# A sweep layer with its two half-batches five steps apart, and the residual added in place

## What was changed

Half 0 runs five steps (`LEAD`) in front of half 1: the loops are cut into stretches, the first with half 0 alone and the last with half 1 alone. The four weight matrices are loaded first, into memory that later holds the residual. ScalarE normalises half 1's batches, VectorE half 0's. The residual is loaded in pieces of half the columns (128 partitions x 64 rows x 32 columns) on ScalarE's queue into four slots and added to `state` in place: the right halves of all batches by GpSimd once the last sweep has passed column 32, then the left halves of half 0 by GpSimd and those of half 1 by VectorE. The output is stored out of `state`.

```diff
--- before.py
+++ after.py
@@ -2136,25 +2136,26 @@
 
     K, PAD = 9, 4
     EDGE = 2
+    LEAD = 5
     HALVES, HB = 2, B // 2
     SWEEPS = [("rows", +1), ("rows", -1), ("cols", +1), ("cols", -1)]
     STEPS = [H - 1, H - 2, W - 1, W - 2]
     with ExitStack() as ctx:
         mem = Names(nc, ctx, "l3")
         state = mem.sbuf("state", [C, B, H, W])
-        wraw = mem.sbuf("wraw", [C, C, K])
-
-
         taps_hi = mem.sbuf("taps_hi", [C, 4, K, C], FP32R)
         taps_lo = mem.sbuf("taps_lo", [C, 4, K, C], FP32R)
         carry_hi = mem.sbuf("carry_hi", [C, HALVES, HB, EDGE + W + EDGE], FP32R)
         carry_lo = mem.sbuf("carry_lo", [C, HALVES, HB, EDGE + W + EDGE], FP32R)
-        xres = mem.sbuf("xres", [C, 2, HW // 2])
+        SLOTS, MID = 4, W // 2
+        xres = mem.sbuf("xres", [C, SLOTS, H, MID])
+        wraws = [xres[:, :, :, :].rearrange("c s h w -> c (s h w)")[:, s * C * K:(s + 1) * C * K].rearrange("c (i k) -> c i k", k=K)
+                 for s in range(4)]
...
         x_loaded = [mem.sem(f"x_loaded{b}") for b in range(B)]
-        w_loaded = mem.sem("w_loaded")
+        w_loaded = [mem.sem(f"w_loaded{s}") for s in range(4)]
         wt_ready = mem.sem("wt_ready")
         wt_copied = mem.sem("wt_copied")
...
-        res_loaded = [mem.sem(f"res_loaded{h}") for h in range(2)]
-        out_ready = mem.sem("out_ready")
-        stored = [mem.sem(f"stored{h}") for h in range(2)]
+        res_loaded = [mem.sem(f"res_loaded{k}") for k in range(SLOTS)]
+        right_added = mem.sem("right_added")
+        left_added = [mem.sem(f"left_added{h}") for h in range(HALVES)]
+        stored = mem.sem("stored")
 
...
+        BEFORE = [0, STEPS[0], STEPS[0] + STEPS[1] + 1, STEPS[0] + STEPS[1] + 1 + STEPS[2]]
+
+        def stretches():
+
+            yield LEAD, [(0, 0, 0)]
+            for s in range(4):
+                yield STEPS[s] - LEAD, [(1, s, 0), (0, s, LEAD)]
+                if s < 3:
+                    yield LEAD, [(1, s, STEPS[s] - LEAD), (0, s + 1, 0)]
+            yield LEAD, [(1, 3, STEPS[3] - LEAD)]
+
+        def residual(p):
+
+            return x_in[p % B].rearrange("c (h w) -> c h w", w=W)[:, :, MID * (p < B):MID * (p < B) + MID]
+
         block = ctx.enter_context(nc.Block())
 
         @block.sync
         def _(sp):
+            for s in range(4):
+                sp.dma_start(wraws[s], w_dirs[s]).then_inc(w_loaded[s], 16)
             for b in range(B):
                 sp.dma_start(state[:, b, :, :].rearrange("c h w -> c (h w)"), x_in[b]).then_inc(x_loaded[b], 16)
-                if b % 2 == 1:
-                    s = b // 2
-                    if s:
-
-                        sp.wait_ge(wt_ready, 3 * s)
-                    sp.dma_start(wraw[:, :, :], w_dirs[s]).then_inc(w_loaded, 16)
-            for t in range(2 * B):
-                b, half = t // 2, t % 2
-                src = x_in[b][:, half * (HW // 2):(half + 1) * (HW // 2)]
-                if t >= 2:
-
-                    sp.wait_ge(stored[t % 2], 16 * (t // 2))
-                sp.dma_start(xres[:, t % 2, :], src).then_inc(res_loaded[t % 2], 16)
-                if t >= 1:
-                    u = t - 1
-                    sp.wait_ge(out_ready, u + 1)
-                    sp.dma_start(out[u // 2][:, (u % 2) * (HW // 2):(u % 2 + 1) * (HW // 2)],
-                                 xres[:, u % 2, :]).then_inc(stored[u % 2], 16)
-            u = 2 * B - 1
-            sp.wait_ge(out_ready, u + 1)
-            sp.dma_start(out[u // 2][:, (u % 2) * (HW // 2):(u % 2 + 1) * (HW // 2)],
-                         xres[:, u % 2, :]).then_inc(stored[u % 2], 16)
-            sp.wait_ge(stored[0], 16 * B)
-            sp.wait_ge(stored[1], 16 * B)
+            for b in range(B):
+                for part in range(2):
+                    if b < HB:
+                        sp.wait_ge(left_added[0], b + 1)
+                    else:
+                        sp.wait_ge(right_added, b + 1)
+                        sp.wait_ge(left_added[1], 2 * (b - HB) + part + 1)
+                    sp.dma_start(out[b][:, part * (HW // 2):(part + 1) * (HW // 2)],
+                                 state[:, b, part * (H // 2):(part + 1) * (H // 2), :].rearrange("c h w -> c (h w)")).then_inc(stored, 16)
+            sp.wait_ge(stored, 32 * B)
 
         @block.tensor
         def _(pe):
             n = 0
             for s in range(4):
-                pe.wait_ge(w_loaded, 16 * (s + 1))
+                pe.wait_ge(w_loaded[s], 16)
...
                     for k in ks:
-                        last = pe.transpose(wt_ps[n % 2][:, (k - k0) * C:(k - k0 + 1) * C], wraw[:, :, k], sh.ident[:, :])
+                        last = pe.transpose(wt_ps[n % 2][:, (k - k0) * C:(k - k0 + 1) * C], wraws[s][:, :, k], sh.ident[:, :])
                     last.then_inc(wt_ready, 1)
                     n += 1
             pe.wait_ge(wt_copied, n)
             order = [PAD] + [k for k in range(K) if k != PAD]
-            done = 0
-            for s, (axis, way) in enumerate(SWEEPS):
-
-                done += axis == "cols" and way > 0
-                with pe.Fori(0, STEPS[s]) as i:
-                    for h in range(HALVES):
-                        passes = [(taps_hi, carry_hi), (taps_lo, carry_hi), (taps_hi, carry_lo)]
-
-                        pe.wait_ge(hi_ready[h], i + (done + 1))
-                        for p, (w, carry) in enumerate(passes):
-                            if p == 2:
-                                pe.wait_ge(lo_ready[h], i + (done + 1))
-                            for j, k in enumerate(order):
-                                off = k - PAD
-                                odd = off % 2
-                                lo, ncol = max(0, -off - odd), W - abs(off) + odd
-                                at = EDGE + lo + off
-                                last = pe.matmul(conv[h][:, 0:HB * W].rearrange("c (b w) -> c b w", b=HB)[:, :, lo:lo + ncol],
-                                                 w[:, s, k, :], carry[:, h, :, at:at + ncol],
-                                                 start=(p == 0 and j == 0), stop=(p == 2 and j == K - 1))
-                        last.then_inc(conv_done[h], 1)
-                done += STEPS[s]
+
+            def convolve(h, s, j):
+                passes = [(taps_hi, carry_hi), (taps_lo, carry_hi), (taps_hi, carry_lo)]
+
+                pe.wait_ge(hi_ready[h], j + (BEFORE[s] + 1))
+                for p, (w, carry) in enumerate(passes):
+                    if p == 2:
+                        pe.wait_ge(lo_ready[h], j + (BEFORE[s] + 1))
+                    for q, k in enumerate(order):
+                        off = k - PAD
+                        odd = off % 2
+                        lo, ncol = max(0, -off - odd), W - abs(off) + odd
+                        at = EDGE + lo + off
+                        last = pe.matmul(conv[h][:, 0:HB * W].rearrange("c (b w) -> c b w", b=HB)[:, :, lo:lo + ncol],
+                                         w[:, s, k, :], carry[:, h, :, at:at + ncol],
+                                         start=(p == 0 and q == 0), stop=(p == 2 and q == K - 1))
+                last.then_inc(conv_done[h], 1)
+
+            for steps, parts in stretches():
+                with pe.Fori(0, steps) as i:
+                    for h, s, first in parts:
+                        convolve(h, s, i + first)
 
         @block.scalar
         def _(act):
@@ -2254,6 +2259,32 @@
                     act.activation(taps_hi[:, s, k0:k0 + nk, :].rearrange("c k o -> c (k o)"), wt_ps[n % 2][:, 0:nk * C],
                                    ACT.Copy).then_inc(taps_hi_ready, 1)
                     n += 1
+            for b in range(HB, B):
+                flat_b = state[:, b, :, :].rearrange("c h w -> c (h w)")
+                act.wait_ge(x_loaded[b], 16)
+                last = act.activation(flat_b, flat_b, ACT.Identity, scale=sh.rstd[:, b:b + 1], bias=sh.shift[:, b:b + 1])
+            last.then_inc(line_ready[1], 1)
+            for p in range(2 * B):
+                if SLOTS <= p < B + SLOTS:
+                    act.wait_ge(right_added, p + 1 - SLOTS)
+                elif p >= B + SLOTS:
+                    act.wait_ge(left_added[0], p + 1 - SLOTS - B)
+                act.dma_start(xres[:, p % SLOTS, :, :], residual(p)).then_inc(res_loaded[p % SLOTS], 16)
+
+        @block.gpsimd
+        def _(pool):
+            for b in range(B):
+
+                pool.wait_ge(lo_ready[b // HB], BEFORE[3] + (W - 2 - MID) + 2)
+                pool.wait_ge(res_loaded[b % SLOTS], 16 * (b // SLOTS + 1))
+                half = state[:, b, :, MID:W]
+                pool.tensor_tensor(half, half, xres[:, b % SLOTS, :, :], ALU.add).then_inc(right_added, 1)
+            for b in range(HB):
+
+                pool.wait_ge(lo_ready[0], BEFORE[3] + STEPS[3] + 1)
+                pool.wait_ge(res_loaded[b % SLOTS], 16 * ((B + b) // SLOTS + 1))
+                half = state[:, b, :, 0:MID]
```

(73 more changed lines are left out.)

## What the kernel has to compute

```python
def sweep_fwd(seq, w):
    def step(carry, row):
        new = row + jax.nn.relu(conv1d(carry, w))
        return (new, new)
    _, out = jax.lax.scan(step, seq[0], seq[1:])
    return jnp.concatenate([seq[:1], out], axis=0)

def sweep_bwd(seq, w):
    rev = seq[::-1]
    def step(carry, row):
        new = row + jax.nn.relu(conv1d(carry, w))
        return (new, new)
    _, out = jax.lax.scan(step, rev[0], rev[1:-1])
    return jnp.concatenate([seq[:1], out[::-1], seq[-1:]], axis=0)

rows = sweep_bwd(sweep_fwd(rows, wd), wu)
cols = sweep_bwd(sweep_fwd(cols, wr), wl)
...
x = x + _L3_conv_ref(_gn(x), L3_conv_w_d, L3_conv_w_u, L3_conv_w_r, L3_conv_w_l)
```

## Where the time went without the edit

| what | value |
| --- | --- |
| profiled execution, its own time | 6553.68 us |
| its span | 6552.0 us |
| busy share of the span: TensorE / VectorE / ScalarE / GpSimd | 80% / 64% / 37% / 40% |
| first weight load of this layer issued | 4733.7 us |
| first and last weight transpose | 4747.3 and 4783.2 us |
| first matmul of half 0's sweep | 4784.5 us |
| TensorE, 6000 to 6200 us | 200.0 us busy, granted clock 1.00 |
| VectorE in the same stretch | 113.4 us busy |
| first residual add | 6411.1 us |
| from there to the end | about 141 us |

### Its profile

How to read it: one execution, slowest core, us unless ns; L and a number is a source line. 1 busy time by engine, 2 the same in 40 slices (tenths; PEclk the granted TensorE clock), 3 DMA queues, 4 the chain that set the end, 5 groups by cost and what they waited for, 6 DMA issues and landing times. The chain is left out here.

```text
span 6552.0 us, 128523 instructions
## 1 busy us (share of the span) xinstructions
PE 5258.2 (80%) x49774; PEld 4298.5 (66%) x49774; DVE 4223.7 (64%) x7200; ACT 2402.4 (37%) x4300; POOL 2602.1 (40%) x1480
## 2 busy tenths in 40 slices
PE   2878787878887885085856869999889999999991
PEld 1656565555555563074745647777689999999991
DVE  5767777767777775686877668888543333555553
ACT  2666666656666664132322146666300000000000
POOL 1545454545445453164746569999600000000000
PEclk9989888989898897597979989999989999999995
DMA  3000000000000001232312110101120000000006
GB/s 131 15 27 28 15 28 28 19 23 28 15 28 15 28 15 40 62 98 67 99 60 82 40 47 33 46 34 47 62 88 0 0 0 0 0 0 0 0 0 192
DMA packets 86633, 252.25 MB, mean 38 GB/s; under 512 B 26144, under 2 KB 27424, under 8 KB 76960
## 3 DMA queue, kind: packets, MB, share of 16 engines
q1 hardware_dynamic: 86176, 246.08, 11.0%
HBM read 139.49 MB, written 67.11 MB: 32 GB/s over the span
## 5 line engine op out<-in xcount | busy, mean ns | idle before, releaser
L2305 DVE SCALAR_TENSOR_TENSOR l_state<-l_conv,l_state 128x256 f32 x500 | 292.7, 585 | 783.1 <-PE l_conv L2241 783.1
L527 POOL TENSOR_TENSOR l_probs<-l_probs,l_inv 128x1024 f32<-128x1024 f32 x256 | 493.0, 1931 | 567.5 <-DVE l_inv L937 566.9
L1438 PE MATMUL l_gather_ps<-l_wdiag,l_stage 128*128 128x128 f32 x4608 | 547.2, 279 | 163.9 <-DVE l_wdiag L1593 163.8
L1438 PEld LDWEIGHTS l_gather_ps<-l_wdiag,l_stage 128*128 128x128 f32 x4608 | 537.2, 195 | 208.0 <-issue 150.0
L2107 DVE SCALAR_TENSOR_TENSOR l_acc<-l_xpad,l_w,l_acc 128x1024 f32<-128x1024 f32 x448 | 574.7, 1290 | 138.9 <-ACT l_acc L2008 125.5
L1928 POOL TENSOR_TENSOR l_sum<-l_sum,l_prod 128x1024 f32<-128x1024 f32 x256 | 614.9, 2402 | 87.4 <-ACT l_prod L2024 63.3
L2241 PE MATMUL l_conv<-l_carry_hi,l_taps_lo 128*128 128x248 f32 (+2 forms) x4500 | 624.8, 284 | 0.0
L2241 PE MATMUL l_conv<-l_carry_hi,l_taps_hi 128*128 128x248 f32 (+2 forms) x4500 | 622.0, 283 | 2.8 <-DVE l_carry_hi L2271 1.9
L2241 PE MATMUL l_conv<-l_carry_lo,l_taps_hi 128*128 128x248 f32 (+2 forms) x4500 | 619.3, 282 | 0.0
L2241 PEld LDWEIGHTS l_conv<-l_carry_hi,l_taps_hi 128*128 128x128 f32 x4500 | 575.8, 189 | 3.3 <-DVE l_carry_hi L2271 2.1
L2241 PEld LDWEIGHTS l_conv<-l_carry_hi,l_taps_lo 128*128 128x128 f32 x4500 | 577.9, 190 | 0.0
(11 more groups left out here) (289 smaller groups left out, 9457.5 us busy)
## 6 DMA issues: line engine op xcount, KB each, us to landing
l_xleft<-l_xt SPq DMA_DIRECT2D x64, 283.5 KB
l_xright<-l_xt SPq DMA_DIRECT2D x64, 283.5 KB
stat_xs<-in_x SPq DMA_DIRECT2D x8, 2048.0 KB, 23.1
l_hats<-in_x SPq DMA_DIRECT2D x8, 2048.0 KB, 7.9
l_xraw<-in_x SPq DMA_DIRECT2D x8, 2048.0 KB, 8.7
after_layer<-l_xraw SPq DMA_DIRECT2D x64, 256.0 KB, 2.0
l_xblk<-after_layer SPq DMA_DIRECT2D x32, 512.0 KB, 4.8
l_xres<-after_layer SPq DMA_DIRECT2D x32, 512.0 KB, 4.4
```

The source lines that it names most:

```text
L527: pool.tensor_tensor(part, part, inv[:, u, cols].rearrange("c (j o) -> c j o", o=1).to_broadcast([C, 4, KEYS]), ALU.mult).then_inc(scaled_ ...
L1438: last = pe.matmul(gather_ps[u][y // 4][:, y % 4 * C:(y % 4 + 1) * C], stage[:, u, y + k // 3, :], wdiag[:, y % SLOTS, k, :], start=(k == ...
L2305: dve.scalar_tensor_tensor(row, conv[h][:, 0:HB * W].rearrange("c (b w) -> c b w", b=HB), 0.0, row, op0=ALU.max, op1=ALU.add).then_inc(lin ...
```

## Measured

The kernel now needs 1.2% less time.

The changed kernel takes 6477.34 us (median, 6473.99 to 6480.68, four runs) against 6557.81 us before: ratio 0.9878, 95% interval 0.9860 to 0.9895. The profiled span fell from 6552.0 to 6475.6 us, 76.4 us.

A forecast was written before the change was run, and what follows sets the result against it. The number of matmuls, unchanged, sets the sweeps' time; only entry and tail can move. 6389 + 65 (stores) + 56 (loads) = 6510, plus a few us of latency and 5 us between span and time: 6520 us, range 6485 to 6558.

The forecast's parts named there:

- the first store: After half 0's last step and GpSimd's left adds of 4.8 us each: stores were to start near 6389 us.
- latency and for the difference between span and time: End of the sum: a few us of latency, and 5 us between span and time, added to 6510.
- the size of the tail: Behind the first store: 65 us for 16.8 MB of stores plus some 56 us for four remaining residual loads.
- the residual in pieces of 128 bytes: Tail loads: 20 to 35 ns a piece, 11 to 17 us per load of 8192 pieces, some 56 us for four.
- the right-half adds: Residual adds on the right halves of the columns: claimed to hide under the last sweep.
- The entry: Before the sweeps: weights first, transposes done near 4757 us, half 0 starting near 4767 instead of 4784, half 1 near 4793.
- The five lone steps at the end: End of the sweeps, half 1 alone: give back 6 to 7 us; sweeps end near 6407 us.
- half 0's end: Last sweep: half 0 ends near 6384 us, and its left adds and the stores follow from there.

## Looking back

### Why the prediction was right in direction and 43 us too high

The change was forecast to make the kernel faster, and it did, but the forecast of 6520 us was 43 us too high, and the measured 6477.3 us lie below its range of 6485 to 6558.

The main cause of the measured gain is that the layer's residual is added in place. Before, the output was stored out of the two slots into which the residual was loaded, so each load waited for a store to land: 9.3 us for each 1 MB, with the DMA engines idle for part of it. With the sum made in `state` and stored from there, and nothing else changed, the old kernel took 6493.7 instead of 6556.1 us: 62 us of the 80 that the whole change brings.

The forecast's sum put the first store at 6389 us, a tail of 121 us behind it (65 for stores, 56 for loads), and about 10 us for latency and for the difference between span and time. Measured were 6411.3 us, 64.3 us and, for that difference, 1.8 us. So the tail was 57 us too long, the first store 22 us too early and the rest 8 us too much; that only 43 us are left is luck, since two errors of opposite sign partly cancel.

Point by point:

- The step that failed is the size of the tail. The forecast took the 141 us at a DMA share of 70.7% as 100 us of transfer work, 65 us of it for the 16.8 MB of stores, and so let the new tail last 121 us from the first store. The share was no measure of work: with the residual in place the same 31.46 MB went through in 81 us at a share of 94.2%, which is 76 us of busy time instead of 100, and at 428 GB/s over the 65 us in which both kinds ran. In the changed kernel the new tail took 64.3 us from the first store to the end (6411.3 to 6475.6 us), and the stores took 62.3% of 65 us on their queue, 40 us instead of 65.
- The second term that was too large is the residual in pieces of 128 bytes. The forecast took 11 to 17 us for each 1 MB load, from a stretch of 508-byte pieces at 143 GB/s; but there the engines were only six tenths busy, and that row does not say that the pieces were the limit. (By its own 20 to 35 ns a piece, on 16 engines, the load is 10 to 18 us; and the four loads are a quarter of the residual, not the half that the forecast calls them.) In the changed kernel such loads ran at 205 to 210 GB/s where no other transfer ran, about 5 us for 1 MB; on their queue, where one partly overlaps the next, eight took 19.0% of 280 us, 6.6 us each. The forecast for four was 56 us; they took 41.0% of 65 us, 27 us, beside the stores.
- What was missed is that GpSimd's adds stop VectorE. The forecast hid the right-half adds under the last sweep. In fact VectorE's cast and subtraction each lasted until the GpSimd add that ran had ended (2.76 and 4.73 us instead of 0.47 and 0.60), TensorE ran out of work and then had a lower granted clock (0.98 and 0.94 over two stretches of 100 us), and the sweep lost 21 us. With each of these adds cut into 16 instructions the kernel took 6456.6 instead of 6477.3 us, TensorE lost no matmul, and half 0's left adds and the first store started at 6384.8 and 6389.4 us, where the forecast had half 0 end at 6384 us and the stores start at 6389. In the Trainium skill, page "SBUF — State Buffer", section "Who interferes with whom", GpSimd's ports are said to be VectorE's second pair, held for a whole instruction by whoever comes first, while the other fully blocks. It lists the cast, in VectorE's two-port modes, and operations with two inputs in SBUF among those that can be blocked, and says that one with at most one SBUF input, outside those modes, is not. The trace agrees, the rectified add at 0.77 us included.
- The entry came out as forecast, in part by luck: half 0 was forecast to start at 4767 us and half 1 at 4793; they started at 4767.6 and 4793.0, and the sixth half-step 10 us ahead of before. But the transposes were done near 4753 us, not 4757, and the four normalisations behind them waited 3.9 us for the input, a wait that the forecast did not have.
- The five lone steps at the end were forecast to cost 6 to 7 us. The last five half-steps took 32.8 us (6404.3 to 6437.1) against 16.2 at the pace of before (5 x 3.245), because GpSimd's four left adds stopped VectorE there too; the granted clock was 0.52 from 6410 to 6420 us, nearly all of it at the lower level of 1.2 GHz, after an idle time of 3.84 us, and nine matmuls took 2.27 us instead of 1.24. With the 21 us of the right adds this is why the sweeps ended at 6438.0 us and not near 6407 as forecast. Little of it lay on the path: transfers ran from 6411.3 us on, and with half 0 one step in front, where the last step had ended before the first store, the time from that store to the end was only 3 us shorter (61.3 us).
- The end follows half 0's end, as the sum had it. With half 0 one step in front instead of five, the last step ended 2.3 us earlier, but the first store started 27 us later and the kernel took 6500.6 instead of 6477.3 us.

How the parts sum: the first store starts at 6411.3 instead of 6413.4 us, so what the entry and the lead bring is nearly all given back by GpSimd's adds (21 us). From there the tail goes from 139 us to 78 by the in-place sum (6413.5 to 6491.6 us in that run) and to 64 by the rest, with 21 MB in it instead of 31.5. How much of those last 14 us comes from adding the right halves early was not run alone.

### What to carry to other kernels

Do not read a mean DMA share as transfer work: at 70.7% the same bytes showed 100 us of busy time, and 76 us once no load waited for a store. Look at what each load is issued behind, and if it is a store that must land, store from another buffer than the one that is being refilled. (More slots might break the same chain; that was not run.) An add that is given to GpSimd in order to hide it is hidden only if VectorE's instructions beside it do not need what it holds; cut it into instructions shorter than VectorE's slack (here 128 elements, 0.46 us). When the transfers are what lasts, get the first store out early, even where that leaves the engines with lone, slower steps.

### What was not expected of the hardware

- One of VectorE's casts or subtractions gets through for each GpSimd add: in the trace the cast ended just behind the first add and the subtraction just behind the second, so one step of a half met two adds, 7.5 us for a cast and a subtraction that take 1.1 us alone.
- Loads and stores mixed went at 413 to 437 GB/s in nearly all slices (428 GB/s over 65 us, in the run with the sum in place alone). The Trainium skill, page "SBUF — State Buffer", section "Summary: rules for kernel authors", gives about 358 GB/s for transfers between HBM and SBUF; on this chip, with one core at work, the measured rate is higher, and the measurement decides.
- Loads in pieces of 128 bytes ran at 205 to 210 GB/s, about half of the rate of long ones.
